# Edge counts of a graph network: one PSUM bank for two tiles over 19 nodes, and compares that make two groups of tiles at once

### What does this kernel compute?

```python
def L0(x, src, dst, rel_ids, W_self, b_self, W_msg, b_msg, rel_emb):
    msg = (x[src] + rel_emb[rel_ids]) @ W_msg.T + b_msg
    agg = segment_sum(msg, dst, N) / jnp.maximum(deg, 1.0)[:, None]
    return x @ W_self.T + b_self + agg

def sage_conv(x, src, dst, W_l, W_r, b):
    agg = segment_sum(x[src], dst, N) / jnp.maximum(deg, 1.0)[:, None]
    return agg @ W_l.T + b + x @ W_r.T

x = layernorm(x + L0(x, ...))
h = sage_conv(x, ..., W1_l, W1_r, b1)
h = h * jax.nn.sigmoid(h)
x = layernorm(x + sage_conv(h, ..., W2_l, W2_r, b2))
```

### What does the change do?

Each window now spans 19 nodes and belongs to two tiles (a set). Its 25 blocks fill 475 columns, so it fits in one PSUM bank; four banks make a ring of four sets. A tile has one count product of 275 columns in place of two of 143 and 132. ScalarE still copies in two halves, now for each set. The share for the next window and its relation are made for each set. VectorE makes the one-hot rows of groups 0 and 1 singly and then of two groups with one pair of compares, in four buffers in place of three. The iota for the relations is the common one, so four GpSimd iotas fall away. The program's scratch for dynamic DMA is set to 8192. The checks of the input's shape at the end follow the new windows.

```diff
-SLOTS = 3
-RING = 2
+SLOTS = 4
+SINGLY = 2
+SCRATCH = 8192
+RING = 4
-GROUP_W = 38
-MOST_SHIFT = GROUP_W - TILE_W
+SET_W = 19
+MOST_SHIFT = SET_W - TILE_W
...
-        def window(group, half):
-            count = HALVES[half].stop - HALVES[half].start
-            return ps[:, 2 * (group % RING) + half, 0:count * GROUP_W].rearrange(
-                "p (b w) -> p b w", w=GROUP_W)
+        def window(tiles):
+            return ps[:, tiles % RING, 0:BLOCKS * SET_W].rearrange(
+                "p (b w) -> p b w", w=SET_W)
...
-                for half in range(2):
-                    act.wait_ge(counted[half], group + 1)
-
-                    if group:
-                        act.wait_ge(copied[half], group)
-                    nc.scalar.copy(A[:, HALVES[half], bass.ds(bases[group % 8], GROUP_W)],
-                                   window(group, half)).then_inc(copied[half], 1)
+                for tiles in range(group * PAIRS, (group + 1) * PAIRS):
+                    act.wait_ge(counted, tiles + 1)
+
+                    for half in range(2):
+
+                        if tiles:
+                            act.wait_ge(copied[half], tiles)
+                        nc.scalar.copy(
+                            A[:, HALVES[half], bass.ds(bases[tiles % 8], SET_W)],
+                            window(tiles)[:, HALVES[half]]).then_inc(copied[half], 1)
...
-                pe.wait_ge(v_hot, group + 1)
-                for t in range(GROUP):
-                    last = blocks(0, t)
-                    if t + 1 < GROUP:
-                        types(t)
-                last.then_inc(counted[0], 1)
-                blocks(1, 0)
-                blocks(1, 1)
-                types(GROUP - 1)
-                blocks(1, 2)
-                if not ends:
-                    share(0)
-                blocks(1, 3).then_inc(counted[1], 1)
-                if not ends:
-                    share(1)
-                    nc.tensor.matmul(relations(then)[:, 0:1], row(tiles[-1], TYPE_AT, P),
-                                     next_node[:, group:group + 1], start=False, stop=False,
-                                     skip_group_check=True).then_inc(released, 1)
+                pe.wait_ge(v_hot, hot_made(group))
+                for t in (0, PAIR):
+                    tiles = (GROUP * group + t) // PAIR
+                    blocks(t)
+                    types(t)
+                    types(t + 1)
+                    blocks(t + 1).then_inc(counted, 1)
+                    if tiles + 1 < SETS:
+                        last = share(tiles)
+                if group + 1 < GROUPS:
+                    last.then_inc(released, 1)
...
+                def share(tiles):
+
+                    then, tile = tiles + 1, PAIR * tiles + 1
+                    if then >= RING:
+                        wait_sets_copied(pe, then - RING + 1)
...
-            def one_hots(group):
+            def one_hots(group, count):
...
-                rows = hot_slots[hot_slot(group)]
-                pairs = slice(group * PAIRS, (group + 1) * PAIRS)
+                slot, made = hot_slot(group), count * PAIRS
+                rows = hot[:, slot:slot + count].rearrange("p s h c t -> p (s h) c t")
+                pairs = slice(group * PAIRS, group * PAIRS + made)
                 if group >= SLOTS:
-                    dve.wait_ge(released, group - SLOTS + 1)
+                    dve.wait_ge(released, group + count - SLOTS)
...
             for group in range(GROUPS):
-                one_hots(group)
+                if group < SINGLY:
+                    one_hots(group, 1)
+                elif group % 2 == 0:
+                    one_hots(group, 2)
```

More of the change, by code:

```diff
@@ L25 @@
 TILES = 416
+SETS = TILES // PAIR
 GROUPS = TILES // GROUP
@@ L28 @@
 REST = E - FULL_TILES * P
-SLOTS = 3
-RING = 2
+SLOTS = 4
+SINGLY = 2
+SCRATCH = 8192
+RING = 4
 BLOCKS = (N + P - 1) // P
 TILE_W = 11
-GROUP_W = 38
-MOST_SHIFT = GROUP_W - TILE_W
+SET_W = 19
+MOST_SHIFT = SET_W - TILE_W
 HALVES = (slice(0, 13), slice(13, BLOCKS))
 TILE_C = BLOCKS * TILE_W
[L38 to L43, removed]
+REL_C = (BLOCKS - 1) * SET_W
+LAST_BASE = N - 4
+WIDTH = LAST_BASE + SET_W
 CHUNK = 512
@@ L130 @@
 NO_NODE = 4096
-assert TYPE_COL[-1] + TYPE_W <= GROUP_W and GROUPS % (2 * NEXT) == 0
-assert WIDTH % 2 == 0 and 13 * GROUP_W <= 512 and LAST <= P and CHUNKS == 7
+assert GROUPS % (2 * NEXT) == 0 and SETS % 8 == 0
+assert WIDTH % 2 == 0 and BLOCKS * SET_W <= 512 and LAST <= P and CHUNKS == 7
 assert N - (BLOCKS - 1) * P <= REL_ROW and EARLY * SUB + SUB > EARLY_TILES
@@ L164, in hot_slot, with hot_made @@
     return group % SLOTS
+def hot_made(group):
+    return group + 1 if group < SINGLY else SINGLY + (group - SINGLY) // 2 + 1
 def slot_of(q):
@@ L283, in by_tile, with by_set @@
             return buffer.rearrange("p (g t) -> p g t", t=GROUP)
+        def by_set(buffer):
+            return buffer.rearrange("p (s t) -> p s t", t=PAIR)
         def sum_T(q):
@@ L341, in dense_bank, with relations @@
             return (6, 2)[slot_of(q)]
-        def window(group, half):
-            count = HALVES[half].stop - HALVES[half].start
-            return ps[:, 2 * (group % RING) + half, 0:count * GROUP_W].rearrange(
-                "p (b w) -> p b w", w=GROUP_W)
-        def relations(group):
-            return ps[:, 2 * (group % RING) + 1, REL_C:REL_C + GROUP_W]
+        def window(tiles):
+            return ps[:, tiles % RING, 0:BLOCKS * SET_W].rearrange(
+                "p (b w) -> p b w", w=SET_W)
+        def relations(tiles):
+            return ps[:, tiles % RING, REL_C:REL_C + SET_W]
         def projected(c):
@@ L386, in gnn_program @@
         v_hot = sem("v_hot")
-        counted = [sem(f"counted{k}") for k in range(2)]
+        counted = sem("counted")
         released = sem("released")
@@ L419, in gnn_program, with wait_sets_copied @@
         table_checked = sem("table_checked")
+        def wait_sets_copied(eng, sets):
+            for half in range(2):
+                eng.wait_ge(copied[half], sets)
         def wait_copied(eng, groups):
-            for half in range(2):
-                eng.wait_ge(copied[half], groups)
+            wait_sets_copied(eng, PAIRS * groups)
         free_words = whole.bitcast(F32)
@@ L941, in _ @@
                     act.wait_ge(base_ready, 2)
-                if group % 8 == 0:
+                if group % 4 == 0:
                     bases = nc.values_load_multi_w_load_instructions(
-                        base_i[0:1, group:group + 8],
+                        base_i[0:1, group * PAIRS:group * PAIRS + 8],
                         engines=[mybir.EngineType.Activation], min_val=0, max_val=LAST_BASE,
                         skip_runtime_bounds_check_because="they have been clipped")[1]
-                for half in range(2):
-                    act.wait_ge(counted[half], group + 1)
-                    if group:
-                        act.wait_ge(copied[half], group)
-                    nc.scalar.copy(A[:, HALVES[half], bass.ds(bases[group % 8], GROUP_W)],
-                                   window(group, half)).then_inc(copied[half], 1)
+                for tiles in range(group * PAIRS, (group + 1) * PAIRS):
+                    act.wait_ge(counted, tiles + 1)
+                    for half in range(2):
+                        if tiles:
[3 more added lines that the diff above has]
+                            window(tiles)[:, HALVES[half]]).then_inc(copied[half], 1)
                 for c in range(1, CHUNKS):
@@ L998, in row, with blocks @@
             def row(tile, at, width):
-                return hot_slots[hot_slot(tile // GROUP)][
+                return hot[:, hot_slot(tile // GROUP)][
                     :, tile % GROUP // PAIR, at:at + width, tile % PAIR]
-            def blocks_of(tile, half):
-                return row(tile, M_AT, TILE_C).rearrange("p (b w) -> p b w", w=TILE_W)[
-                    :, HALVES[half], :]
             def count(group, places):
[L1007 to L1011, removed]
+                def blocks(t):
+                    tile = GROUP * group + t
+                    at = bass.ds(places[t], TILE_W) if t % PAIR else slice(0, TILE_W)
@@ L1012, in blocks @@
                     return nc.tensor.matmul(
-                        window(group, half)[:, :, at[t]], row(tiles[t], LOW_AT, P),
-                        blocks_of(tiles[t], half), start=group == half == t == 0,
-                        stop=t == GROUP - 1, skip_group_check=True)
+                        window(tile // PAIR)[:, :, at], row(tile, LOW_AT, P),
+                        row(tile, M_AT, TILE_C).rearrange("p (b w) -> p b w", w=TILE_W),
+                        start=tile == 0, stop=t % PAIR == 1, skip_group_check=True)
@@ L1017, in types @@
                 def types(t):
-                    column = slice(TYPE_COL[t], TYPE_COL[t] + TYPE_W)
+                    tile = GROUP * group + t
                     return nc.tensor.matmul(
```

(110 more changed lines are left out.)

89 lines of the change are left out of this document (39 added, 50 removed).

### What does the profiler show before the change?

One profiled execution on the slowest core, in us unless ns is written; L12 is line 12 of the kernel. 1 busy time (PEld: TensorE's weight loads), 2 busy tenths in 40 slices (PEclk: granted clock), 3 DMA queues, 4 the chain that ended last, 5 costly groups with the idle time before them and its releaser, 6 DMA issues.

```text
span 327.0 us, 10318 instructions
## 1 busy us (share of the span) xinstructions
PE 317.4 (97%) x3878; PEld 245.6 (75%) x3878; DVE 232.1 (71%) x632; ACT 167.1 (51%) x370; POOL 5.0 (2%) x20
## 2 busy tenths in 40 slices
PE   5999999999999999999999999999999999999994
PEld 3999999999999999999974554554564545545663
DVE  7999989999999999999686964404408246145154
ACT  2888767789788798797722331321322311211212
POOL 6000000000000000000000000000000000000000
PEclk9999999999999999999999999999999999999999
DMA  6300000000000000000021111111011112220111
GB/s 217 114 4 2 2 4 10 2 5 10 4 2 9 3 6 8 5 5 6 5 59 24 28 26 24 27 24 29 12 22 24 26 28 58 52 56 28 33 45 37
DMA packets 22087, 8.88 MB, mean 27 GB/s; under 512 B 16671, under 2 KB 21652, under 8 KB 22036
## 3 DMA queue, kind: packets, MB, share of 16 engines
q1 hardware_dynamic: 21748, 8.10, 10.1%
q10 hardware_dynamic: 288, 0.07, 0.1%
HBM read 3.02 MB, written 1.60 MB: 14 GB/s over the span
## 4 chain that ended last, share of the span: by engine, by line
PE 93%; ACT 3%; issue 1%; DVE 1%; POOL 1%; ACTq 0%; DVEq 0%; POOLq 0%
PE ps L1114 40%; PE ps L1092 20%; PE ps L1012 19%; PE ps L1187 4%; PE ps L1168 4%; PE ps L1064 2%; ACT counts L952 2%; PE ps L1144 2%; PE ps L1019 1%; PE ps L1029 1%; POOL iota L815 1%; PE ps L1199 1%; ACT scaled L895 1%; PE ps L1049 0%; DVE stats L1519 0%
## 5 line engine op out<-in xcount | busy, mean ns | idle before, releaser
L1114 PE MATMUL ps<-counts,table 128*128 128x512 f16 (+3 forms) x785 | 134.0, 329 | 0.0
L952 ACT CAST counts<-ps 128x494 f32 x208 | 107.0, 576 | 26.3 <-PE ps L1012 25.0
L1114 PEld LDWEIGHTS ps<-counts,table 128*128 128x128 f16 x785 | 63.9, 97 | 65.1 <-issue 0.4
L1092 PE MATMUL ps<-table,counts 128*128 128x128 f16 x1200 | 81.9, 219 | 0.0
L1092 PEld LDWEIGHTS ps<-table,counts 128*128 128x128 f16 x1200 | 67.8, 97 | 0.0
L1012 PE MATMUL ps<-hot 128*128 128x143 f16 (+1 forms) x560 | 59.9, 232 | 0.4 <-issue 0.4
L1408 DVE TENSOR_TENSOR hot<-iota,edges 128x1100 f16<-128x1100 f16 x70 | 50.6, 723 | 0.0
L1012 PEld LDWEIGHTS ps<-hot 128*128 128x128 f16 x560 | 48.1, 101 | 1.0 <-DVE hot L1408 0.5
L1401 DVE TENSOR_TENSOR hot<-iota,edge_rows 128x768 f16<-128x768 f16 x70 | 38.5, 550 | 1.9 <-PE ps L1049 1.5
L1019 PE MATMUL ps<-window_hot,hot 128*128 128x19 f16 x280 | 38.8, 178 | 0.0
L895 ACT ACTIVATE scaled<-ps,rdeg 128x128 f32<-128x128 f32 (+1 forms) x74 | 21.4, 372 | 22.0 <-PE ps L1168 22.0
(11 more groups left out here) (146 smaller groups left out, 318.9 us busy)
## 6 DMA issues: line engine op xcount, KB each, us to landing
edge_rows<-table SPq DMA_TRANSPOSE x54, 2.3
table<-x_turned SPq DMA_DIRECT2D x1, 832.0 KB, 8.0
out<-new_first SPq DMA_DIRECT2D x3, 256.0 KB, 2.6
table<-x_turned SPq DMA_DIRECT2D x1, 512.0 KB, 6.5
out<-hot SPq DMA_DIRECT2D x2, 256.0 KB
window_hot<-table SPq DMA_TRANSPOSE x23, 2.3
iota<-table SPq DMA_TRANSPOSE x21, 2.3
counts<-counts SPq DMA_DIRECT2D x6, 53.0 KB
```

Source lines behind the costliest of these rows:

```text
L952: nc.scalar.copy(A[:, HALVES[half], bass.ds(bases[group % 8], GROUP_W)], window(group, half)).then_inc(copied[half], 1)
L1092: last = nc.tensor.matmul(ps[:, sums_bank(q), at:at + P], A[:, b, tile * P:(tile + 1) * P], table0[:, b, which, :], start=k == at == 0, st ...
L1114: last = nc.tensor.matmul(ps[:, sums_bank(q), 0:nodes], table[:, b, which, :], A[:, b, at:at + nodes], start=b == which == 0, stop=b + 1 = ...
```

### How long did it take before?

| | before |
|---|---|
| median of 3 runs | 329.02 us (328.7 to 329.13) |
| span of the profiled execution | 327.0 us |
| TensorE busy | 317.4 us (97%) |
| VectorE busy | 232.1 us (71%) |
| ScalarE busy | 167.1 us (51%) |
| granted TensorE clock | full in every slice |
| chain that ended last | TensorE 93%, ScalarE 3%, VectorE 1% |

### What did the forecast say?

The prediction took TensorE to end the chain of waits nearly everywhere, with VectorE and ScalarE nearly full. 329 us - 2 (VectorE) + 5 (waits for ScalarE's copies) + 0.5 (coarser handing over) gave about 332.5 us, range 326 to 340.

### What happened to the run time?

Slower: a run takes 1.4% more time than it did.

The changed kernel takes 333.69 us (median of 4 runs, 332.83 to 334.42) against 328.86 us before. The ratio is 1.0139, with a 95% interval of 1.0118 to 1.0159: slower by 4.6 us by the ratio (the medians differ by 4.8 us). The profiled execution took 332.83 us, the shortest of the four, and its span is 330.9 us against 327.0 us, so the traces show 3.9 us of the loss. The last count product ends at 161.7 us before and at 165.2 us after: the counting runs a little past the 158 us given ahead.

What follows compares the result with a forecast made beforehand.

Steps and rivals of the forecast that it cites:

- a group of TensorE stays at about 0.71 us: TensorE, per group: four count products replace eight (0.49 to 0.47 us), eight small ones replace seven; within 1 us over 104 groups.
- ScalarE's four smaller copies: ScalarE, per group: four half-size copies replace two, 0.93 to 1.29 us; TensorE waits for them, 5 us more.
- strongest way to the other side: ScalarE: a copy's fixed cost is nearer 0.1 us, ScalarE keeps up, 326 us; chance of faster overall 0.27.
- VectorE saves 2 us in the first 16 groups: VectorE, first 16 groups: one pair of compares for two groups saves about 0.13 us a group, 2 us less.
- the coarser handing over: VectorE to its readers: two groups made at once must be finished before either is used, half a us more.
- The sum: Whole kernel: 329 - 2 + 5 + 0.5, about 332.5 us; chance of slower 0.60.

### Why the forecast time held and its reason did not

**The main cause.** The changed kernel is 4.6 us slower chiefly because TensorE's own count of a group grew: 1,447 to 1,486 ns a group over groups 16 to 103, 3.4 us. All of that and more is the one-column relation product behind the share of the next window. It took 34 ns a group and takes 102 ns, 5.9 us in all. It has two parts. The smaller windows need a second share and relation a group, which is one more such product, 25 ns; no run takes this part away alone. And each of the two now holds the next product up for 46 ns in place of 25, as the share ahead of it reads its 25 columns 16 bytes apart. With these columns side by side alone, the kernel took 330.5 us instead of 333.7 us, and the distance was 25 ns again; with them 8 bytes apart alone it took 330.9 us, with 25 ns as well. So 2.7 us of the loss (by the ratios to the kernel before, 1.0139 against 1.0058) is the spacing of these columns, shown by the edit that takes it away.

**Between 8 and 16 bytes.** The Trainium skill, SBUF — State Buffer, under Door 1: The DMA port swizzle, says that SBUF has lines of 16 bytes, and that accesses keep full bandwidth with at least two in a line. The runs agree with this rule: 2 and 8 bytes apart give 25 ns, 16 bytes 46 ns. The same place of the Trainium skill gives 8 bf16 as how far one can stride for free. Read as a step from column to column this does not hold here: a step of 8 f16 (2 bytes each, as bf16) cost 21 ns and a step of 4 nothing measurable, and the measurement decides. The Trainium skill says there, too, that any PSUM pattern that is not contiguous slows products significantly. The share's columns in PSUM stayed 19 apart with 2, 8 and 16 bytes alike, and with 2 and 8 bytes, at 25 ns, the pace of what follows shows no such loss; a product this small might hide one. The record of the share was then 190 ns, against 175 ns for 19 columns side by side in PSUM.

**That a group of TensorE stays at about 0.71 us, give or take 1 us over 104 groups: the step that failed.** From start to start, the medians of all a group's counting products, large and small, add up to 0.73 us before and 0.79 us after. The small products were priced at 30 ns each, and their layout was not looked at: the one-column product took 34 ns a group before and 102 ns after, in the mean. The large ones, the count products, were forecast to go from 0.49 to 0.47 us a group. They went from 516 to 517 ns by the medians, and from 535 to 523 ns with the waits. With the counts in halves again, all else as changed, the kernel took 335.6 us, so the merging saved 1 to 2 us within the new layout.

**That ScalarE's four smaller copies cost 0.36 us a group and TensorE waits for them, 5 us: failed, in size and as the cause.** The copies from group 16 to 103 were busy 89.6 us before and 102.2 us after, which is 0.145 us a group. The price of a half copy had been drawn from scalings of 128 columns, another instruction, and came out at 0.32 us; copies in a row took 0.28 us. Against 0.47 us for a copy of 475 columns that puts the fixed part at about 0.1 us (my estimate), not 0.18 us. The forecast had named this as its strongest way to the other side, with ScalarE keeping up and 326 us. The condition came true and the time did not, as TensorE's own products grew. TensorE's waits ahead of shares even fell, from 1.1 to 0.8 us. ScalarE is close behind all the same: with the share's columns side by side these waits rose to 2.0 us and took part of the gain.

**That VectorE saves 2 us in the first 16 groups: failed.** Group 16 started at 35.06 us before, 35.09 us after, and 35.08 us with the compares made group by group, which took 333.6 us in all. VectorE was busy 99.9% of the time from 14 to 40 us before, and its time still did not count. The starts are those of single traces, and with the share's columns 8 bytes apart group 16 started at 35.7 us, so a saving of some tenths could hide. One of 2 us could not, with 333.6 us for compares by one group and 333.7 us for compares by two. At the start of group 4 the changed kernel was 0.44 us ahead, within the same scatter, and at group 16 it was not ahead.

**That the coarser handing over costs half a us: nothing that can be measured.** The run group by group had the same time (1.0133 against 1.0139), though VectorE's share of the chain was 10% with pairs and 3% without. I read that share as a path of nearly the same length; no run makes it more than that.

**The sum.** 332.5 us was forecast and 333.7 us measured, by luck, as errors cancelled. 5 us for ScalarE and half a us for the handing over did not come, nor did the 2 us that VectorE was to save. TensorE, put at no change within 1 us, cost 3.4 us over groups 16 to 103: 5.9 us more for the one-column products, where the forecast had one more small product a group at 30 ns (2.6 us over these groups), less 2.4 us from counts and relations, where it had 20 ns a group (1.7 us).

**Left open.** With the share's columns side by side the kernel is still 1.9 us above before. 0.8 us of it lies in groups 16 to 103; there the one-column products cost 27 ns a group more than before, and relations and shares 18 ns less. 0.6 us lies behind the last aggregation product, and that stretch scattered from 5.4 to 6.6 us over traces of kernels that are the same there. No run isolates these. Nor was the number of copies isolated: with one copy a set in place of two the kernel took 339.6 us, but there most copies stood waiting for their predecessor, 20.9 us in all.

### What carries over to other kernels?

When a one-hot table is made for more tiles at once, look at the layout that its reader gets: eight entries innermost instead of four put the columns of a small product 16 bytes apart, and cost 42 ns a group where the count and relation products together gave back 28. Where TensorE is the bound, take the distances from start to start, product by product, from one trace to the other; busy shares and the chain pointed at VectorE and ScalarE here. Cutting a copy or a window in two also doubles what is done once for each, and the small product at a window's edge counts like any other.

### What did the runs show that was not expected?

- A slow read shows in the product behind it. The product right behind the share of 25 columns started after 33 ns, as behind any small product. The one after that came 46 ns later instead of 25, though it follows a product of one column.
- The price of the distance is a step between the two layouts: 8 bytes cost nothing measurable over 2 (share records 191 and 190 ns), 16 bytes cost 21 ns a share (212 ns).
- Two halves of a copy are worth more than their fixed cost where each copy waits for the one before: with one copy of 475 columns a set ScalarE was busy less with copies (119.8 us against 122.0 us in the whole run), and the kernel was 6 us slower.
